# One graph kernel: the edge-distance network computed inside the last stage instead of ahead of it

## The diff under test

The stage "dist" is dropped and its work is put into the slots of "second". `Period` numbers the pairs: in the even slot of a period, PE makes the first product of pair n and the second product of pair n-1, ACT squares both, DVE sums them and ACT makes the inverse roots by Ln and Exp, where DVE made them in eight small steps before. In the odd slot DVE scales, PE transposes and ACT applies Gelu to both, after which it loads the table for Exp and Ln again. Six slots without a unit (`2 * LEAD`) run ahead of unit 0. `pX` takes two PSUM banks, so `pL` and `pW` have one each: logits of u wait until DVE has subtracted the maximum of u-1, and values, now behind the logits and the turned distances, wait until u-1 is weighed. The diff is shown without the change of indentation.

```diff
+LEAD = 3
+
+
+class Period:
+
+
+    def __init__(self, u):
+        self.n = u.off // 2 + LEAD
+
+    def new(self):
+        return 0 <= self.n < PAIRS
+
+    def old(self):
+        return 1 <= self.n <= PAIRS
+
+    def valid(self):
...
-def slots(total, skew, body):
-    for k in range(total + skew):
+def slots(total, skew, body, ahead=0):
+    for k in range(-ahead, total + skew):
...
-        with ExitStack() as dist:
-            D = XT[:, 0:PAIRS * COLS]
-            with ExitStack() as ph:
-                sbp, semp = places(ph, "dist")
...
+        D = XT[:, 0:PAIRS * COLS]
...
-    pA, pL, pW, pS, pF, pD = bank[0], [bank[1], bank[2]], [bank[3], bank[4]], bank[5], bank[6], bank[7]
+    pA, pL, pW, pS, pF, pD = bank[0], bank[1], bank[2], bank[5], bank[6], bank[7]
+    pX = [bank[3], bank[4]]
...
+    def load_distances(p):
+        atleast(sp, d_linear, p.n - 1)
+        sp.dma_start(ea[p.n % 2][:, :], ea3[:, p.n * COLS:(p.n + 1) * COLS]).then_inc(ea_in[p.n % 2], 16)
...
     def slot(u):
+        p = Period(u)
+        if u.off % 2 == 0 and p.new():
+            load_distances(p)
...
-    slots(UNITS, 1, slot)
+    slots(UNITS, 1, slot, 2 * LEAD)
...
-            atleast(pool, linear, u.count(-1))
+            atleast(pool, linear, 2 * u.count(-1))
...
         pe.wait_ge(held, u.count(1))
-        atleast(pe, term_made, u.count(-1))
-        d = D[:, bass.ds(u.halves(0) * COLS, COLS)]
-        sel = c128("dA") if b == 0 else c128("dB")
-
-        nc.tensor.matmul(pL[b][:, :], c128("Wqq"), xe[b][:, :], start=True, stop=False)
-        nc.tensor.matmul(pL[b][:, :], sel, d, start=False, stop=True)
-        nc.tensor.matmul(pW[b][:, :], c128("Wv"), xe[b][:, :], start=True, stop=False)
-        nc.tensor.matmul(pW[b][:, :], sel, d, start=False, stop=True).then_inc(linear, 1)
+        pe.wait_ge(d_made, u.halves(2))
+        atleast(pe, below_made, u.count(0))
+        nc.tensor.matmul(pL[:, :], c128("Wqq"), xe[b][:, :], start=True, stop=False)
+        nc.tensor.matmul(pL[:, :], c128("dB") if b else c128("dA"), D[:, bass.ds(u.halves(0) * COLS, COLS)],
+                         start=False, stop=True).then_inc(linear, 1)
+
+    def values(u):
+        b = u.off % 2
+        atleast(pe, term_made, u.count(0))
+        nc.tensor.matmul(pW[:, :], c128("Wv"), xe[b][:, :], start=True, stop=False)
+        nc.tensor.matmul(pW[:, :], c128("dB") if b else c128("dA"), D[:, bass.ds(u.halves(0) * COLS, COLS)],
+                         start=False, stop=True).then_inc(linear, 1)
+
+    def distances(p):
+        atleast(pe, d_made, p.n)
+        if p.new():
+            pe.wait_ge(ea_in[p.n % 2], 16 * (p.n // 2 + 1))
+            for j in range(4):
+                c = slice(j * 128, (j + 1) * 128)
+                last = nc.tensor.matmul(pX[0][:, c], ea[p.n % 2][:, c], Wd1[:, :], start=True, stop=True)
+        if p.old():
+            nc.tensor.matmul(pX[1][:, :], ones[:, :], b2parts[:, :, :].rearrange("k j m -> k (j m)"),
+                             start=True, stop=False)
+            for j in range(4):
+                c = slice(j * 128, (j + 1) * 128)
+                last = nc.tensor.matmul(pX[1][:, c], d1[:, c], Wd2[:, :], start=False, stop=(j == 3))
+        last.then_inc(d_linear, 1)
+
+    def turn_distances(p):
+        pe.wait_ge(d_normed, p.n + 1)
+        for k in range(2):
+            for j in range(4):
+                if (p.new(), p.old())[k]:
+                    last = nc.tensor.transpose(pX[k][:, j * 128:(j + 1) * 128],
+                                               nrm[k][:, 2 * j:2 * j + 2, :].rearrange("p r f -> p (r f)"), ident)
+        last.then_inc(d_turned, 1)

     def slot(u):
+        p = Period(u)
         if u.valid(UNITS):
             turn(u)
+        if u.off % 2 == 0 and p.valid():
+            distances(p)
         if u.back(1).valid(UNITS):
             logits(u)
+        if u.off % 2 == 1 and p.valid():
+            turn_distances(p)
+        if u.valid(UNITS):
+            values(u)
         if u.back(1).valid(UNITS):

-    slots(UNITS, 5, slot)
+    slots(UNITS, 5, slot, 2 * LEAD)

...
+    def square_distances(p):
+        act.wait_ge(d_linear, p.n + 1)
+        atleast(act, d_summed, p.n)
+        for k in range(2):
+            if (p.new(), p.old())[k]:
+                last = nc.scalar.activation(d_sq[k][:, :, :], pX[k][:, :].rearrange("p (r f) -> p r f", f=F),
+                                            ACT.Square, scale=F ** -0.5)
+        last.then_inc(d_squared, 1)
+
+    def guess_distance_roots(p):
+        act.wait_ge(d_summed, p.n + 1)
+        atleast(act, d_roots_made, p.n)
+        nc.scalar.activation(d_ve[:, :], d_s2[:, :], ACT.Identity, bias=eps1[:, :]).then_inc(d_ve_made, 1)
+        act.wait_ge(d_ve_made, p.n + 1)
+        nc.scalar.activation(d_ln[:, :], d_ve[:, :], ACT.Ln).then_inc(d_ln_made, 1)
+        act.wait_ge(d_ln_made, p.n + 1)
+        nc.scalar.activation(d_guess[:, :], d_ln[:, :], ACT.Exp, scale=-0.5).then_inc(d_guess_made, 1)
+        act.wait_ge(d_guess_made, p.n + 1)
+        nc.scalar.activation(d_halved[:, :], d_guess[:, :], ACT.Square, scale=0.5 ** 0.5).then_inc(d_halves_made, 1)
+
+    def gelus(p):
+        act.wait_ge(d_turned, p.n + 1)
+        if p.new():
+            last = nc.scalar.activation(d1[:, :], pX[0][:, :], ACT.Gelu, bias=c128("b1"), scale=c128("g1"))
+        if p.old():
+            last = nc.scalar.activation(D[:, (p.n - 1) * COLS:p.n * COLS], pX[1][:, :], ACT.Gelu,
+                                        bias=c128("b2"), scale=c128("g2"))
+        last.then_inc(d_made, 1)
+        act.add_instruction(mybir.InstLoadActFuncSet(
+            name=nc.get_next_instruction_name(), engine=mybir.EngineType.Activation, act_func_set_id=EXP_AND_LN))
+
     def slot(u):
+        p = Period(u)
         if u.back(2).valid(UNITS):
             copy(u)
+        if u.off % 2 == 0 and p.valid():
+            square_distances(p)
         if u.back(1).valid(UNITS):
             exps(u.back(1))
+        if u.off % 2 == 0 and p.valid():
+            guess_distance_roots(p)
         if u.back(3).valid(UNITS):
             guess_roots(u.back(3))
+        if u.off % 2 == 1 and p.valid():
+            gelus(p)
         if u.back(2).valid(UNITS):
...
-        dve.wait_ge(linear, u.count(1))
+        dve.wait_ge(linear, 2 * u.count(0) + 1)
...
-        nc.vector.tensor_tensor_scan(top[b][:, 1:], mask[u.off % 4][:, :], pL[b][:, :], before, ALU.add, ALU.max)\
+        nc.vector.tensor_tensor_scan(top[b][:, 1:], mask[u.off % 4][:, :], pL[:, :], before, ALU.add, ALU.max)\
...
-        nc.vector.tensor_tensor(below[:, :], pL[b][:, :], top[b][:, 1:], ALU.subtract).then_inc(below_made, 1)
+        nc.vector.tensor_tensor(below[:, :], pL[:, :], top[b][:, 1:], ALU.subtract).then_inc(below_made, 1)
...
         dve.wait_ge(exps_made, u.count(1))
-        nc.vector.tensor_tensor(term[b][64:128, :], term[b][64:128, :], pW[b][64:128, :], ALU.mult)\
+        dve.wait_ge(linear, 2 * u.count(1))
+        nc.vector.tensor_tensor(term[b][64:128, :], term[b][64:128, :], pW[64:128, :], ALU.mult)\
             .then_inc(term_made, 1)
...
+    def sum_distances(p):
+        dve.wait_ge(d_squared, p.n + 1)
+        atleast(dve, d_ve_made, p.n)
+        if p.n == 0:
+            nc.vector.memset(d_s2[:, 8:16], 1.0)
+        for k in range(2):
+            if (p.new(), p.old())[k]:
+                last = nc.vector.tensor_reduce(d_s2[:, 8 * k:8 * k + 8], d_sq[k][:, :, :], AX.X, ALU.add)
+        last.then_inc(d_summed, 1)
+
+    def norm_distances(p):
+        dve.wait_ge(d_halves_made, p.n + 1)
+        nc.vector.scalar_tensor_tensor(d_off[:, :], d_ve[:, :], -1.0, d_halved[:, :], ALU.mult, ALU.mult)\
+            .then_inc(d_off_made, 1)
+        dve.wait_ge(d_off_made, p.n + 1)
+        nc.vector.scalar_tensor_tensor(d_w[:, :], d_off[:, :], 1.5, d_guess[:, :], ALU.add, ALU.mult)\
+            .then_inc(d_roots_made, 1)
+        dve.wait_ge(d_roots_made, p.n + 1)
+        atleast(dve, d_turned, p.n)
+        for k in range(2):
+            if (p.new(), p.old())[k]:
+                last = nc.vector.tensor_tensor(
+                    nrm[k][:, :, :], pX[k][:, :].rearrange("p (r f) -> p r f", f=F),
+                    d_w[:, 8 * k:8 * k + 8].unsqueeze(2).to_broadcast([128, 8, F]), ALU.mult)
+        last.then_inc(d_normed, 1)
...
             refine_quotient(b)
+        if p.valid():
+            if u.off % 2 == 0:
+                sum_distances(p)
+            else:
+                norm_distances(p)
```

More of the change, by code:

```diff
@@ new lines, in gnn, with _, slot, after_matmuls @@
+        D = XT[:, 0:PAIRS * COLS]
+        with ExitStack() as ph:
+            sbp, semp = places(ph, "second")
+            pairs = [sbp(f"pairs{i}", [128, 4, 2 * F]) for i in range(4)]
+            mask = [sbp(f"mask{i}", [128, COLS], bf16) for i in range(4)]
+            goes = [sbp(f"goes{i}", [128, COLS], bf16) for i in range(4)]
+            xe = [sbp(f"xe{i}", [128, COLS]) for i in range(2)]
```

(225 more changed lines are left out.)

405 lines of the change are left out of this document (110 added, 295 removed).

## The program it belongs to

```python
def _L1_gnn_ref(source, target, features, hood_coords, Wd1, bd1, g1, b1, Wd2, bd2, g2, b2, W1, W2, W3):
    ...
    d = jax.nn.gelu(layer_norm(x @ Wd1 + bd1, g1, b1), approximate=False)
    d = jax.nn.gelu(layer_norm(d @ Wd2 + bd2, g2, b2), approximate=False)
    ...
    logits = w1[target] - w2[source] + d
    seg_max = jax.ops.segment_max(logits, target, num_segments=m)
    ...
    e = jnp.exp(logits - seg_max[target])
    denom = jax.ops.segment_sum(e, target, num_segments=m)
    a = e / denom[target]
    out = jax.ops.segment_sum(a * (w3[source] + d), target, num_segments=m)
    return out
    ...
    x = _layernorm(x + _L1_gnn_ref(src, dst, x, edge_attr_3, ...), axis=-1)
```

## Where the time went without the edit

| | |
|---|---|
| median of 3 runs | 1872.2 us (1865.94 to 1873.29) |
| the profiled execution: its time / its span | 1864.08 us / 1862.2 us |
| mean granted TensorE clock of the span | 0.888 |
| busy share PE / DVE / ACT / POOL | 72% / 77% / 45% / 57% |

### One profiled run, no edit

One profiled execution on the slowest core, in us unless ns is written; L12 is line 12 of the kernel. 1 busy time (PEld: TensorE's weight loads), 2 busy tenths in 40 slices (PEclk: granted clock), 3 DMA queues, 4 the chain that ended last, 5 costly groups with the idle time before them and its releaser, 6 DMA issues. The chain is left out here.

```text
span 1862.2 us, 22146 instructions
## 1 busy us (share of the span) xinstructions
PE 1337.9 (72%) x5621; PEld 788.7 (42%) x5621; DVE 1430.1 (77%) x3038; ACT 837.1 (45%) x1895; POOL 1056.4 (57%) x1054
## 2 busy tenths in 40 slices
PE   5788888888888600699998808858667777777663
PEld 4555555555555300244444507744233333333321
DVE  2788898989889778599999817867667677677665
ACT  1677777777777500244444304543223233233322
POOL 2666676667667400047777750015677777777665
PEclk9999999999999855799999856879888798888887
DMA  2455555656555620112122200012121222222110
GB/s 82 142 171 178 184 186 171 183 163 184 169 183 180 134 55 0 27 40 56 51 55 55 52 19 5 4 36 51 38 48 47 49 49 49 50 51 50 46 34 16
DMA packets 160221, 155.67 MB, mean 84 GB/s; under 512 B 82412, under 2 KB 102427, under 8 KB 160096
## 3 DMA queue, kind: packets, MB, share of 16 engines
q1 hardware_dynamic: 128096, 124.16, 21.5%
q0 software_dynamic: 32000, 30.10, 8.6%
HBM read 70.73 MB, written 73.04 MB: 77 GB/s over the span
## 5 line engine op out<-in xcount | busy, mean ns | idle before, releaser
L436 POOL DMA_INDIRECT dense_pairs<-in_x_dram,gix x400 | 416.8, 1042 | 218.7 <-issue 112.9
L1478 POOL DMA_INDIRECT second_pairs<-x_table,gix x200 | 214.8, 1074 | 214.1 <-POOLq L1254 138.5
L1484 POOL DMA_INDIRECT out_dram<-second_orow,last_rows x200 | 210.3, 1051 | 109.5 <-issue 58.4
L462 PE MATMUL twin<-AC,dense_hb 128*128 128x256 f32 x784 | 196.3, 394 | 78.5 <-issue 42.0
L973 POOL DMA_INDIRECT x_table<-first_xr,first_stage x200 | 204.6, 1023 | 54.3 <-issue 51.8
L462 PEld LDWEIGHTS twin<-AC,dense_hb 128*128 128x128 f32 x784 | 142.7, 192 | 110.0 <-issue 50.6
L1633 DVE TENSOR_TENSOR_SCAN second_xe<-second_goes,second_xe,twin 64x512 f32<-64x512 bf16 x50 | 64.3, 1286 | 95.1 <-remote 41.2
L967 POOL COPY first_stage<-first_rows 128x4 int32<-128x4 int32 x50 | 10.0, 199 | 203.7 <-POOLq L688 119.4
L454 PE MATMUL bank<-dense_xT,Mblk 128*128 128x512 f32 x196 | 109.1, 639 | 21.3 <-issue 13.1
L470 PE MATMUL bank<-prm,dense_xT 128*128 128x128 f32 x784 | 107.5, 280 | 8.1 <-DVE dense_yc L658 4.6
L1020 PE MATMUL twin<-first_zb,Mhead 128*128 128x512 f32 x200 | 110.7, 639 | 0.2
(11 more groups left out here) (274 smaller groups left out, 3412.6 us busy)
## 6 DMA issues: line engine op xcount, KB each, us to landing
dense_rows<-in_x_dram SPq DMA_DIRECT2D x98, 256.0 KB
x_table<-dense_xr SPq DMA_DIRECT2D x98, 256.0 KB
out_dram<-dense_orow SPq DMA_DIRECT2D x98, 256.0 KB
XT<-dense_turned SPq DMA_DIRECT2D x50, 256.0 KB
dense_pairs<-in_x_dram,gix POOLq DMA_INDIRECT x400
target_rows<-first_xr SPq DMA_DIRECT2D x50, 128.0 KB
second_pairs<-target_rows SPq DMA_DIRECT2D x50, 128.0 KB
second_mask<-mask_rows SPq DMA_DIRECT2D x50, 128.0 KB
```

What stands on the lines that cost most here:

```text
L436: pool.indirect_dma_start(out=pairs[b][:, j % 4, F * (j // 4):F * (j // 4) + F], out_offset=None, in_=x, in_offset=bass.IndirectOffsetOnAx ...
L462: last = nc.tensor.matmul(pGC[b][:, j * 256:(j + 1) * 256], hb[b][:, j * 128:(j + 1) * 128], AC[:, :], start=True, stop=True)
L1478: pool.indirect_dma_start(out=pairs[u.off % 4][:, j, 0:F], out_offset=None, in_=x1, in_offset=bass.IndirectOffsetOnAxis(ap=gix[:, 8 * u.of ...
L1484: pool.indirect_dma_start(out=out, out_offset=bass.IndirectOffsetOnAxis(ap=last_rows[:, 4 * u.off + j:4 * u.off + j + 1], axis=0), in_=oro ...
```

## Expected

The prediction took POOL to pace the last stage, 10.9 of 11.85 us per unit. Its terms, -129 us for the dropped stage, +22 us lead and +43 us unit slowdown, gave -64 us: 1808 us, range 1762 to 1858.

## Measured

The edit saved 3.1% of the run time.

The changed kernel takes 1814.2 us (median of 10 runs, 1806.4 to 1825.0) beside 1872.8 us before (10 runs, 1865.1 to 1882.5): -58.6 us, ratio 0.9694, interval 0.9664 to 0.9723. 1808 us were forecast.

The account below looks back on a forecast made before the run.

Parts of the forecast that it names:

- -129 us for the stage: Ahead of the last stage: dropping the separate distance stage, where POOL is idle, removes 128.9 us.
- +22 us for the lead: Six slots ahead of unit 0: three periods of 10 us each, some 8 us hidden behind the first gathers.
- 0.85 us a unit: Last stage: the added distance work slows each unit by this much, +43 us over 50 units.
- POOL sets the pace: Last stage before the change: POOL's busy time and issue gaps take 462 of 500 us, 10.9 of 11.85 us per unit.
- no engine overflows: Last stage after the change: PE needs 10.5, DVE 9.8, ACT 6.6 us per unit, against 11.85 us.
- more exchanges between them: Slots of the last stage: square, sum, roots and turn, Gelu, reload add handoffs between engines; no size of its own.
- single banks: Last stage: one bank each ties logits and values to DVE, adding to the per-unit loss; no size of its own.
- the low clock: Last stage: at PE's 1.2 GHz, part of the 0.86 mean, a slot will overrun the pace; no size of its own.
- ACT's table loads: Each pair in the last stage: two loads of 1.28 us, within 6.1 us of added ACT work.
- DVE's added work: Last stage: 3.2 us per pair, 1.6 us per unit, bringing DVE to 9.8 us per unit.
- PE's added work: Last stage: 4.3 us per pair, 2.1 us per unit, bringing PE to 10.5 us per unit.
- The strongest other side: Last stage: the PE, ACT, DVE chain becomes the pace at 14.3 us per unit, +122 us, 1887 us; slower had chance 0.08.

## Looking back

### Why the prediction was right, and where it was not

- **The cause of the gain.** The main cause is that a stage of its own, 129 us in which POOL did nothing, is gone from a kernel whose stages follow one another. With six slots of lead in its place, the way from the start of the distance work to the first unit fell from 138.4 to 35.0 us, -103.4 us. Forecast: -129 us for the stage and +22 us for the lead, -107 us. The lead measured +25.4 us: 35.0 us in place of the 9.6 us that the last stage took before to its first unit. The estimate of 10 us for each of its three periods was low for the later two (13.1 and 12.6 us) and high for the first (7.7 us).
- **What was given back.** The prediction put 0.85 us a unit, +43 us, on the last stage. The traces show +1.3 us a unit (+63.2 us over 49 units, in an execution slower than its median), the medians some +45 us. The sum came out at 1808 us for 1814.2 us measured. That 43 us met some 45 us is in good part luck, since of the reasons given for it only one was borne out, and that one for about half (below).
- **POOL sets the pace: right for the kernel before, not for the changed one.** The prediction read it from busy time and issue gaps, 10.9 us of 11.85 us a unit (169 gathers in 500 us are 11.83 us; from the first to the last unit it is 11.63 us). In the kernel before PE waits for gathers that have not landed, 60.1 us of 480 us, and without the scatters it takes 1704.8 us in place of 1865.4 us. The prediction then laid the added work beside that pace and judged that no engine overflows. But PE, DVE and ACT, which need 8.6 us a unit before and 10.0 us after, and POOL, which needs 10.9 us and about 10.2 us (busy and issue gaps of 580 us over 44.9 units), make units of 11.6 and 12.9 us. After the change that is 2.7 us more than the larger need; PE waits for gathers 2.2 us of 580 us only, while POOL waits for finished rows 116.6 us. With them stand results of PE that reach DVE late, 83.6 us of DVE's waits in the same 580 us and none with six DMAs to a unit (last section). The loss over what PE, DVE and ACT need is 3.0 us a unit in both kernels, and in the changed one six indirect DMAs of POOL to a unit instead of eight take all of it away (1670.8 us, beside 1669.3 us with four).
- **The reasons given for the 0.85 us.** They were PE, DVE and ACT near POOL's pace, more exchanges between them, single banks, and the low clock. Single banks: no price; with them alone the kernel before takes 1866.1 us beside 1865.4 us. ACT's table loads: no price; with Square for Gelu and no loads the changed kernel takes 1814.9 us. DVE's added work: with a quarter of it 1824.8 us, nothing back, though DVE is busy 96% once two or more scatters of a unit are gone. PE's added work: with a quarter of it 1787.1 us, ratio to before 0.9553 (0.9484 to 0.9622) where the change has 0.9694 (0.9664 to 0.9723), so about half of the price, some 26 us. The rest is open: with all three made lighter it still took 1797.2 us, and the exchanges themselves were never taken away.
- **The low clock.** The prediction took it as given and as a cause of overruns. It goes with the waits: the granted clock is 1.00 in the steady stretch of the three kernels with two or four scatters of a unit left out, and 0.87 and 0.88 in this stage of the kernels before and after. In one wait of the changed kernel it can be watched: 1.00 from 1251.0 to 1253.5 us, then PE idle for 6.4 us, then 0.50 (1.2 GHz) from 1259.9 to 1262.0 us. The Trainium skill, "TensorE: Matmul & The Clock Gate", section "HAM oscillation", describes a kernel in which waits between groups of matmuls bring the half clock back time after time; these traces agree (1.00, and 0.87 and 0.88). It isn't free: PE is busy 8.3 us a unit before and 9.7 us after, and 7.2 and 8.8 us without the scatters. So an estimated 1 us a unit of PE's time is the clock's, about a third of the 3.0 us at most. How much of it reaches the time, no run shows.
- **The strongest other side** was that the chain through PE, ACT and DVE becomes the pace at 14.3 us a unit, a figure worked out from no row. That chain needs 10.0 us when nothing else disturbs it. Yet the unit went to 12.9 us in the trace, half of the way, with POOL waiting for the other engines.

### What to carry to other kernels

Work of a stage that leaves an engine idle can be moved into a stage that another engine paces, and the gain is the stage minus its lead, minus what the moved work adds to every unit (here 129 us, 25 us and some 45 us). But measure what the host stage needs with its pacing engine relieved (leave out part of its DMAs): here that showed a loss of 3 us a unit, more than all that the moved work cost, which appears between six and eight indirect DMAs of POOL to a unit, and of which no lightening of PE, DVE or ACT gave back more than a quarter (12.9 to 12.25 us a unit). That an engine has the most work per unit doesn't make it the pace: look whether the others wait for it. A price put on banks, table loads or busy time by argument should be taken away alone before it is believed.

### What was not expected of the hardware

With POOL loaded, results of PE reach the other engines long after PE's records end. One such place after the change (timeline, start and duration in us; L1460 turns the held targets of the unit before, L1397 the gathered pairs of the next; L1588 is the hold, the scan with which DVE begins a unit):

```profile
1250.24 0.60 PE L1460 MATMUL bank<-prm,second_xe 128*128 128x128 f32 x4
...
1250.67 0.60 PE L1397 MATMUL twin<-prm,second_pairs 128*128 128x128 f32 x4
...
1252.48 1.02 PE L1450 MATMUL bank<-second_top,minus 128*128 128x512 f32 x2
...
1255.85 0.38 ACT L1491 ACTIVATE second_ln_den<-bank 128x256 f32<-128x256 f32 x1 [6.15 <-remote]
...
1257.31 1.28 DVE L1588 TENSOR_TENSOR_SCAN second_xe<-second_goes,second_xe,twin 64x512 f32<-64x512 bf16 x1 [6.81 <-remote]
...
1259.91 2.04 PE L1406 MATMUL twin<-second_xe,prm 128*128 128x512 f32 x2 [6.41 <-DVE second_below L1607]
```

ACT waits for L1460 and DVE for L1397; both start 5 to 6 us after those ended by the records, and PE stands idle for them in turn. L1450 and L1406 are of one size: ahead of the wait two take 1.02 us, behind it 2.04 us, at the half clock. "remote" says that no record explains the release. The waits of the hold from 1200 to 1780 us after the change, and in the kernel with gathers in place of scatters (us, times, longest):

```profile
DVE second_xe L1588 <- remote: 83.6, 18, 8.3
```

```profile
DVE second_xe L1589 <- remote: 140.5, 21, 6.9
```

Before the change it is 37.7 us in 10 waits from 1300 to 1780 us; in the kernels with no scatters, or two to a unit, there is not one from 1300 to 1600 us. The Trainium skill, "Perfetto Trace Analysis", section "Tensor Engine Instruction", says that the end time of a matmul is estimated, and that the semaphore is updated when PSUM has acknowledged the writes. The trace agrees that the recorded end isn't when others may go on; whether PE itself ran late or only its signal did, and how POOL's DMAs bring it about, no run here shows.
